# A scan kernel on one core: another order of the side work within a scan step

## The chip, the core and the metric

The kernel runs on one core of one Trainium2 chip. Its time is device time in microseconds (us): 9555.74 is the median of three runs of the kernel before (9555.18 to 9558.28). The engines are TensorE (PE, matmuls and transposes), VectorE (DVE), ScalarE (ACT), GpSimd (POOL) and SyncE (SP), which issues the DMAs. Each works through its own instructions in order and waits for the others by semaphores.

## The reference

Two parts follow each other. The first is a context phase and four Mamba layers over sixteen sequences of 512 positions (shape cut to what matters; `D` 256, inner width `DI` 512, 16 states per channel):

```
def mamba_block(x, ...):
    xi, z = split(x @ in_proj)
    xi = silu(causal depthwise conv with 4 taps of xi + cb)
    dt, Bm, Cm = split(xi @ x_proj)
    dt = softplus(dt @ dt_proj + dtp_b)
    dA  = exp(dt[..., None] * A)
    dBu = dt[..., None] * Bm[:, :, None, :] * xi[..., None]
    h_t = dA_t * h_(t-1) + dBu_t            # the scan, 512 channels x 16 states
    y_t = sum over the 16 states of h_t * C_t
    y = (y + xi * Dp) * silu(z)
    return y @ out_proj
for l in range(4):
    h = h + mamba_block(rmsnorm(h, norm_w[l]), ...)
h = rmsnorm(h, final_norm_w)
```

The second part is one cross-attention layer with 16 heads over a context of 64 positions and an MLP. The change doesn't touch it. Everything is float32.

## The kernel before

A first phase ("pre") runs the context positions through the four layers: 8 scan steps with tables of their own (`PRE_...`), untouched. Then a loop of four blocks of four sequences runs. Each block has 16 scan steps, one for each layer and sequence (step n is layer n // 4, sequence n % 4), and then the attention part.

**A scan step.** The inner width is 4 groups c of 128 channels; with 16 states each that is 64 rows g of the scan, each a 128 x 512 `tensor_tensor_scan` on DVE (L912). A *unit* v is a pair of rows, so a step has units 0 to 31; a *quad* w is two units, four scans. Each engine has a `body(ph, n)` that walks over v:

- PE: first the jobs that a table puts at unit v, then `sum_pair` (L453: adds two finished products of an earlier unit to the accumulator bank, as transposing matmuls; before, of unit v-3; at the first pair of a group also the skip transposes, L448), and at odd v `make_input` (L436), the *refill*: 16 small matmuls that write the inputs of the next quad into the four input banks. The refill waits for `state_ready`, that is until the fourth scan of the quad in work has read them. There is one set of input banks.
- ACT: the decays dA of unit v+3 (L672, two exponentials into a ring of 8), each behind the scan that frees its ring slot, then the events of unit v. `ye..` events (eviction of y, L683) come first.
- DVE: the two scans of unit v, then the events of unit v. All DVE events stand at odd v, in the gap while PE refills.
- POOL: the product of unit v (state times C, L1139), which waits for the two scans of v, then the events of unit v (`dtx`, L1160: dt times x). At units 24, 26, 28 and 30 it also builds the diagonals for the next step (L1148).

**The side work** is what makes the operands of the next step and finishes the last: `sq`, `ms`, `rstd` (L695 to L700, with two activation table loads), `norm0/1` (L922, they write xn); `xi0` to `xi3` and `z0` to `z3` (PE L478, L483; ACT evicts at L719 and L733); three `tap` operations per group (DVE L940); `silu_x` and `silu_z` (L736 to L748); `xp` (L489), `bT` (L493), `dt0` to `dt3` (L499) with the softplus pieces on ACT (L769 to L779) and DVE (`q` L946, `less` L951, `ndt` L957); `dtx` on POOL and `dxT` on PE (L504), which turns it for the refill; `yt` (L509), `gate` (L962), `out0/1` (L516) and `res` (L967). The tables `MAIN_PE`, `MAIN_ACT`, `MAIN_ACT_FIRST`, `MAIN_DVE` and `MAIN_POOL` say at which unit each is issued and for which step (the number beside the name is added to n). A name with ".0" is one k part of a job.

**Banks.** Jobs on PE go into three banks of PSUM; `MAIN_BANK` gives each job its bank. A job waits until the job before it on the same bank has been read by ACT or DVE.

Of the kernel before, what the change touches and what calls it, by code (L numbers as in the profile page):

```python
# [1374 lines left out]
```

## Time and profile before

| | us |
|---|---|
| median of 3 runs | 9555.74 |
| the profiled execution | 9558.28 |
| its span, first to last instruction | 9556.5 |
| busy: PE, DVE, POOL, ACT | 7775.7, 7480.0, 6237.7, 5965.1 |
| mean granted clock of PE | 0.928 |

Reading it: busy times are shares of one execution, averaged over stages that have different limits. A timeline row has the start (us from the span's start), the time until the last of its merged instructions ends, engine, line, shapes and count; in brackets is the idle time ahead of it and what ended it. An fp32 matmul stands in the trace as two instructions, so `make_input` is x32 there. PE's matmuls are pipelined and their ends modelled: what a job takes is best read from its start to the start of the next. "PEclk" is the granted clock as a share of 2.4 GHz: 1.00 is 2.4 GHz, 0.50 is 1.2 GHz.

### The profile page before, as it was taken

Reading aid. Unit: us, or ns where it says so; the run is one execution under the profiler, and the core shown is the slowest. Engines: PE = TensorE matmul, PEld = TensorE weight load, DVE = VectorE, ACT = ScalarE, POOL = GpSimd, SP = SyncE. Lnnn points to the kernel's source line nnn. Section 1 sums busy time; section 2 is a strip of 40 time slices with the busy share of each in tenths; the row PEclk is TensorE's granted clock in tenths of the full one; section 3 lists DMA queues with packets and bytes.
Section 4 is the critical chain, followed back from the end, with each engine's and each line's share of the span. In section 5 each row is a group of like instructions: output and inputs, shape, how many; then the busy total and the mean of one; then the engine's idle time right before and its main releaser. Section 6 shows DMA issues by size and latency. Waiting matters only on the chain.

```text
span 9556.5 us, 188920 instructions
## 1 busy us (share of the span) xinstructions
PE 7775.7 (81%) x67488; PEld 5259.5 (55%) x67488; DVE 7480.0 (78%) x7810; ACT 5965.1 (62%) x9236; POOL 6237.7 (65%) x3268
## 2 busy tenths in 40 slices
PE   7888688888877788888878788888878788888878
PEld 4555455555553455555554455555554455555544
DVE  5777599999974499999973599999973599999962
ACT  5666477777743477777743577777742577777732
POOL 5777478777761277778751377877751477777840
PEclk8888899999988899999988899999989899999989
DMA  1111111111110111111100111111100111111100
GB/s 57 47 47 41 37 45 55 43 40 47 53 33 3 42 57 42 43 42 58 39 33 5 53 47 39 43 54 46 40 33 6 57 43 39 56 46 41 39 33 9
DMA packets 132797, 390.11 MB, mean 41 GB/s; under 512 B 49520, under 2 KB 77620, under 8 KB 94984
## 3 DMA queue, kind: packets, MB, share of 16 engines
q1 hardware_dynamic: 131848, 377.73, 11.1%
q8 instruction: 562, 9.21, 0.4%
q14 instruction: 387, 3.17, 0.1%
HBM read 364.45 MB, written 13.24 MB: 40 GB/s over the span
## 4 chain that ended last, share of the span: by engine, by line
POOL 45%; issue 27%; PE 11%; DVE 3%; ACT 2%; POOLq 1%; DMA 0%; SPq 0%; DVEq 0%; ACTq 0%
POOL arena L1139 40%; PE ps L539 6%; POOL arena L1160 3%; PE ps L620 2%; POOL arena L1148 2%; DVE arena L1080 1%; DVE arena L1071 1%; ACT arena L824 1%; PE ps L586 1%; PE ps L615 0%; POOLq L1135 0%; PE ps L516 0%; PE ps L483 0%; PE ps L478 0%; DVE arena L1084 0%
## 5 line engine op out<-in xcount | busy, mean ns | idle before, releaser
L1139 POOL TENSOR_TENSOR arena<-arena 128x1024 f32<-128x1024 f32 x2304 | 5433.4, 2364 | 1489.8 <-DVE arena L912 1451.5
L912 DVE TENSOR_TENSOR_SCAN arena<-arena,ps 128x512 f32<-128x512 f32 x4608 | 5491.2, 1254 | 726.5 <-PE ps L436 536.3
L672 ACT ACTIVATE arena<-arena,rate 128x512 f32<-128x512 f32 (+1 forms) x4608 | 3130.2, 716 | 1100.4 <-DVE arena L912 1094.8
L453 PEld LDWEIGHTS ps<-csts,arena 128*128 128x128 f32 x18432 | 2186.4, 146 | 564.3 <-issue 456.8
L453 PE MATMUL ps<-csts,arena 128*128 128x128 f32 x18432 | 2442.4, 282 | 25.3 <-POOL arena L1139 25.1
L436 PE MATMUL ps<-arena 32*128 32x128 f32 x36864 | 1406.0, 290 | 923.4 <-DVE arena L912 912.2
L436 PEld LDWEIGHTS ps<-arena 32*128 32x128 f32 x36864 | 1177.8, 192 | 1192.9 <-DVE arena L912 1086.0
L478 PE MATMUL ps<-arena 128*128 128x512 f32 x1152 | 683.2, 727 | 251.7 <-DVE arena L922 182.6
L1160 POOL TENSOR_TENSOR arena<-arena 128x512 f32<-128x512 f32 x288 | 366.8, 1274 | 790.6 <-DVE arena L957 776.9
L483 PE MATMUL ps<-arena 128*128 128x512 f32 x1152 | 596.3, 635 | 19.5 <-DVE arena L957 13.0
L539 PE MATMUL ps<-arena 128*128 128x512 f32 (+2 forms) x1152 | 563.8, 646 | 31.7 <-ACT arena L884 16.3
L516 PE MATMUL ps<-arena 128*128 128x512 f32 x1152 | 556.9, 610 | 4.4 <-DVE arena L962 4.4
L1178 POOL TENSOR_TENSOR arena<-arena 128x512 f32<-128x512 f32 x128 | 133.4, 1043 | 595.2 <-DVE arena L1074 595.2
L478 PEld LDWEIGHTS ps<-arena 128*128 128x128 f32 x1152 | 233.6, 223 | 500.6 <-DVE arena L922 199.6
L940 DVE SCALAR_TENSOR_TENSOR ps<-arena,ps 128x512 f32<-128x512 f32 x576 | 429.3, 745 | 97.1 <-ACT ps L726 91.2
L539 PEld LDWEIGHTS ps<-arena 128*128 128x128 f32 (+1 forms) x1152 | 240.8, 218 | 372.3 <-issue 349.1
L1106 DVE COPY arena<-ps 128x256 f32<-128x256 f32 x64 | 27.2, 425 | 476.9 <-PE ps L620 476.9
L788 ACT ACTIVATE arena<-arena,Dall 128x512 f32<-128x512 f32 x288 | 207.1, 719 | 290.7 <-POOL arena L1160 290.7
L824 ACT ACTIVATE arena<-ps 128x512 f32<-128x512 f32 (+1 forms) x252 | 137.8, 586 | 383.4 <-PE ps L539 313.9
L499 PE MATMUL ps<-arena 33*128 33x512 f32 x576 | 337.7, 669 | 23.2 <-DVE arena L957 23.2
L1148 POOL TENSOR_TENSOR arena<-csts,arena 128x512 f32<-128x512 f32 x288 | 301.7, 1049 | 74.7 <-ACT arena L764 74.7
L683 ACT ACTIVATE arena<-ps 128x512 f32<-128x512 f32 x288 | 170.3, 591 | 282.4 <-PE ps L453 282.3
(102 smaller groups left out, 7583.8 us busy)
## 6 DMA issues: line engine op xcount, KB each, us to landing
arena<-c_rows SPq DMA_DIRECT2D x288, 1024.0 KB, 4.7
arena<-ip_x SPq DMA_DIRECT2D x20, 512.0 KB, 3.7
arena<-ip_z SPq DMA_DIRECT2D x20, 512.0 KB, 4.1
arena<-op_w SPq DMA_DIRECT2D x20, 512.0 KB, 3.8
hT<-xT SPq DMA_DIRECT2D x16, 512.0 KB, 5.2
arena<-w SPq DMA_DIRECT2D x8, 1024.0 KB
out<-arena SPq DMA_DIRECT2D x64, 128.0 KB, 1.7
arena<-xp_w SPq DMA_DIRECT2D x20, 160.0 KB, 2.4
```

The source lines that it names most:

```text
L436: i = nc.tensor.matmul(o, dtxT[rows, c, b, :], diagB[rows, quad, b, :].rearrange("p (i s) -> p i s", s=Q), start=True, stop=True)
L453: i = nc.tensor.matmul(acc[:, b * P:(b + 1) * P], hs[:, place(n, v) + s, b * P:(b + 1) * P], eye, start=False, stop=(v + 1) % CU == 0 and ...
L478: i = nc.tensor.matmul(o, ipx[:, k, c * P:(c + 1) * P], xn[:, k, :], start=k == 0, stop=k == KD - 1)
L483: i = nc.tensor.matmul(o, ipz[:, k, c * P:(c + 1) * P], xn[:, k, :], start=k == 0, stop=k == KD - 1)
L516: i = nc.tensor.matmul(o, opw[:, k, c * P:(c + 1) * P], zs[:, m % ZS, k, :], start=k == 0, stop=k == KI - 1)
L539: last = nc.tensor.matmul(o, lhs, rhs, start=i == 0, stop=i == len(parts) - 1)
L672: nc.scalar.activation(o, i, ACT.Exp, scale=rate[:, ph.layer(n), g:g + 1]).then_inc(decay.sem, 1)
L912: nc.vector.tensor_tensor_scan(hs[:, place(n, v) + g % 2, :], dA[:, g % RING, :], quad[:, g % Q::Q], init[:, n % 2, g:g + 1] if ph.main() ...
L940: i = nc.vector.scalar_tensor_tensor(o, w, taps[:, c, k:k + 1], acc_c, ALU.mult, ALU.add)
L1139: nc.gpsimd.tensor_tensor(hs[:, a:a + 2, :], hs[:, a:a + 2, :], Crep[:, 2 * pair:2 * pair + 2, :], ALU.mult).then_inc(prod.sem, 1)
L1148: nc.gpsimd.tensor_tensor(diagB[:, quad, :, :].rearrange("p b (i s) -> p b i s", s=Q), minus32.unsqueeze(1).unsqueeze(3).broadcast_to(shap ...
L1160: nc.gpsimd.tensor_tensor(dtx, dt[:, c, :], xs[:, m % 2, c, :], ALU.mult).then_inc(dtx_ready.sem, 1)
```

## The change

Only the main tables and what goes with them change; the work is the same.

1. The tables give other units. On PE `xi3` goes from unit 0 to 2; `z3` from 19 and 20 to 8; all four parts of `xp` stand at 8 and 9 (before 8 to 10); `out0` at 10, 11 (before 11, 12); `dxT3` at 13 (before 16); `ms` at 18 (before 22, 23); `xi0`, `xi1`, `xi2` at 25, 28, 31 (before 26, 28, 30). ACT's `sq` and `rstd` go from 21 and 24 to 15 and 19, DVE's `norm0` and `norm1` from 25 to 21 and 23, POOL's `dtx2` from 26 to 28. `dtx3` stays at 12. Some jobs get another bank.
2. PE sums unit v-2 and not v-3, and the y evictions stand one unit earlier.
3. In the main phase `silu_z` of step n comes ahead of `silu_x` of step n+1, both between one pair of table loads, and one semaphore counts both.

```
-MAIN_PE = {0: [("xi3", 1)], 2: [("z0", 1)], 4: [("z1", 1)], 5: [("dt3", 0)], 6: [("z2", 1)], 7: [("yt3", -1)],
-           8: [("xp.0", 1), ("xp.1", 1)], 9: [("xp.2", 1)], 10: [("xp.3", 1)], 11: [("out0.0", -1), ("out0.1", -1)],
...
+MAIN_PE = {2: [("xi3", 1), ("z0", 1)], 4: [("dt3", 0), ("z1", 1)], 6: [("yt3", -1), ("z2", 1)],
+           8: [("xp.0", 1), ("xp.1", 1), ("z3", 1)], 9: [("xp.2", 1), ("xp.3", 1)], 10: [("out0.0", -1), ("out0.1", -1)],
...
-        silu_x, silu_z = Count(sem("silu_x_done"), 1), Count(sem("silu_z_done"), 1)
+        silu = Count(sem("silu_done"), 2)
...
-                    to, w = ahead(ph, n, v - (3 if ph.main() else 2))
+                    to, w = ahead(ph, n, v - 2)
...
+                elif name == "silu_z":
+                    if ph.main():
+                        nc.scalar.preload_act_table_set(SILU)
+                    for k in (3,) if ph.main() else (1, 2, 3):
+                        await_read_of(act, ph, m, f"z{k}")
+                    nc.scalar.activation(zs[:, m % ZS, :, :], zs[:, m % ZS, :, :], ACT.Silu).then_inc(silu.sem, 1)
+                    if not ph.main() or m + 1 == ph.steps:
+                        nc.scalar.preload_act_table_set(LOG_EXP)
                 elif name == "silu_x":
-                    nc.scalar.preload_act_table_set(SILU)
+                    if not ph.main() or m == 0:
+                        nc.scalar.preload_act_table_set(SILU)
                     await_read_of(act, ph, m, "xi3")
...
-                    dve.wait_ge(silu_z.sem, silu_z.at(ph, m, 1))
+                    dve.wait_ge(silu.sem, silu.at(ph, m, 2))
```

In the changed kernel PE's lines have a number one lower (L435 is the refill, L452 the sum, L488 `xp`, L482 z, L503 `dxT`). What PE does between the refill after unit 7 and the one after unit 9, in a steady step, before:

```order
L436 MATMUL ps<-arena 128x32x4 x16
L467 REGISTER_ALU
L487 REGISTER_ALU
L489 MATMUL ps<-arena 80x512 x2
L450 REGISTER_ALU
L453 MATMUL ps<-csts,arena 128x128 x8
L489 MATMUL ps<-arena 80x512
L450 REGISTER_ALU
L453 MATMUL ps<-csts,arena 128x128 x8
L431 REGISTER_ALU
L436 MATMUL ps<-arena 128x32x4 x16
```

And in the changed kernel, in the same place:

```order
L435 MATMUL ps<-arena 128x32x4 x16
L486 REGISTER_ALU
L488 MATMUL ps<-arena 80x512 x2
L466 REGISTER_ALU
L482 MATMUL ps<-arena 128x512 x2
L449 REGISTER_ALU
L452 MATMUL ps<-csts,arena 128x128 x8
L488 MATMUL ps<-arena 80x512 x2
L449 REGISTER_ALU
L452 MATMUL ps<-csts,arena 128x128 x8
L430 REGISTER_ALU
L435 MATMUL ps<-arena 128x32x4 x16
```

The fourth part of `xp` and the whole of `z3` have come between the two refills. PE from the end of unit 11's refill to the refill after unit 13, before (`yt0`, a sum, `bT`, a sum; ahead of these stand two parts of `out0`):

```order
L509 MATMUL ps<-csts,arena 128x128 x4
L450 REGISTER_ALU
L453 MATMUL ps<-csts,arena 128x128 x8
L467 REGISTER_ALU
L493 MATMUL ps<-csts,arena 128x80 x4
L450 REGISTER_ALU
L453 MATMUL ps<-csts,arena 128x128 x8
L431 REGISTER_ALU
L436 MATMUL ps<-arena 128x32x4 x16
```

The changed kernel there (`bT`, `dt0`, a sum, `dxT3`, a sum):

```order
L492 MATMUL ps<-csts,arena 128x80 x4
L466 REGISTER_ALU
L498 MATMUL ps<-arena 128x512
L449 REGISTER_ALU
L452 MATMUL ps<-csts,arena 128x128 x8
L501 REGISTER_ALU
L503 MATMUL ps<-csts,arena 128x128 x4
L449 REGISTER_ALU
L452 MATMUL ps<-csts,arena 128x128 x8
L430 REGISTER_ALU
L435 MATMUL ps<-arena 128x32x4 x16
```

`dxT3` (L503, with its register instruction L501) now stands ahead of this refill. DVE's events in the gap after unit 25, before (`less2`, `norm0`, `ndt2`, `norm1`):

```order
L950 REGISTER_ALU
L951 SCALAR_TENSOR_TENSOR ps<-arena,ps 128x512
L919 REGISTER_ALU
L921 ISA
L922 SCALAR_TENSOR_TENSOR arena<-hT,arena,ps 128x512
L955 REGISTER_ALU
L957 SCALAR_TENSOR_TENSOR arena<-ps,arena 128x512
L922 SCALAR_TENSOR_TENSOR arena<-hT,arena,ps 128x512
```

In the changed kernel this is the gap after unit 21 (`less1`, `norm0`, `ndt1`); `norm1` follows in the gap after 23, and the gap after 25 holds `q2` alone:

```order
L950 REGISTER_ALU
L951 SCALAR_TENSOR_TENSOR ps<-arena,ps 128x512
L919 REGISTER_ALU
L921 ISA
L922 SCALAR_TENSOR_TENSOR arena<-hT,arena,ps 128x512
L955 REGISTER_ALU
L957 SCALAR_TENSOR_TENSOR arena<-ps,arena 128x512
```

## Rows read from the trace of the kernel before

**Rows 1.** The page: busy time by engine, and DVE's busy tenths in 40 slices
```profile
PE 7775.7 (81%) x67488; PEld 5259.5 (55%) x67488; DVE 7480.0 (78%) x7810; ACT 5965.1 (62%) x9236; POOL 6237.7 (65%) x3268
...
DVE  5777599999974499999973599999973599999962
```

**Rows 2.** Windows (header names the columns): one step, and a block's end
```profile
core 0: us, PE busy (x) PEld busy (x) DVE busy (x) ACT busy (x) POOL busy (x), PEclk, DMA share, GB/s
4108.77:4214.60 105.83, 88.54 (x889) 62.05 (x888) 97.08 (x97) 76.96 (x120) 84.16 (x41) 0.97 0.13 47
...
2822.55:3258.99 436.44, 339.93 (x1030) 172.84 (x1030) 152.42 (x257) 137.19 (x226) 43.59 (x41) 0.86 0.09 32
```

**Rows 3.** DVE's waits in that step: us in total, times, longest
```profile
DVE arena L912 <- PE ps L436: 5.9, 8, 2.0
```

**Rows 4.** Timeline of DVE: units 6 and 7, units 8 and 9
```profile
start us, us, engine line op out<-in xcount [idle before <-releaser]
4128.12 4.79 DVE L912 TENSOR_TENSOR_SCAN arena<-arena,ps 128x512 f32<-128x512 f32 x4
...
4134.30 4.79 DVE L912 TENSOR_TENSOR_SCAN arena<-arena,ps 128x512 f32<-128x512 f32 x4 [0.80 <-PE ps L436]
```

**Rows 5.** Timeline of DVE after units 25 and 27
```profile
4184.00 4.79 DVE L912 TENSOR_TENSOR_SCAN arena<-arena,ps 128x512 f32<-128x512 f32 x4 [0.80 <-PE ps L436]
4190.28 0.70 DVE L951 SCALAR_TENSOR_TENSOR ps<-arena,ps 128x512 f32<-128x512 f32 x1 [1.49 <-ACT ps L779]
...
4192.80 4.79 DVE L912 TENSOR_TENSOR_SCAN arena<-arena,ps 128x512 f32<-128x512 f32 x4
...
4201.54 4.80 DVE L912 TENSOR_TENSOR_SCAN arena<-arena,ps 128x512 f32<-128x512 f32 x4 [1.98 <-PE ps L436]
```

**Rows 6.** Window there, columns as in rows 2; then PE's timeline
```profile
4192.00:4196.00 4.00, 3.06 (x4) 1.41 (x5) 4.00 (x5) 1.20 (x2) 0.86 (x2) 0.50 0.65 264
...
4192.94 3.73 PE L478 MATMUL ps<-arena 128*128 128x512 f32 x4 [2.70 <-DVE arena L922]
```

**Rows 7.** Timeline of ACT at rstd
```profile
4185.97 1.28 ACT L695 ACT_TABLE_LOAD   x1
...
4189.16 0.58 ACT L700 ACTIVATE ps<-ps 128x512 f32<-128x512 f32 x1
```

**Rows 8.** Timeline of PE, units 0, 8 to 11
```profile
4108.45 1.98 PE L478 MATMUL ps<-arena 128*128 128x512 f32 x4
4110.27 1.91 PE L453 MATMUL ps<-csts,arena 128*128 128x128 f32 x16
...
4132.97 1.17 PE L436 MATMUL ps<-arena 32*128 32x128 f32 x32 [1.66 <-DVE arena L912]
4134.07 1.94 PE L489 MATMUL ps<-arena 128*80 128x512 f32 x4
4135.85 1.04 PE L453 MATMUL ps<-csts,arena 128*128 128x128 f32 x8
4136.73 1.02 PE L489 MATMUL ps<-arena 128*80 128x512 f32 x2
...
4142.05 1.88 PE L516 MATMUL ps<-arena 128*128 128x512 f32 x4
4143.77 0.60 PE L448 MATMUL ps<-csts,arena 128*128 128x128 f32 x4
...
4145.39 1.17 PE L436 MATMUL ps<-arena 32*128 32x128 f32 x32 [0.15 <-DVE arena L912]
```

**Rows 9.** Timeline of POOL, then of PE, after unit 13
```profile
4149.25 2.38 POOL L1139 TENSOR_TENSOR arena<-arena 128x1024 f32<-128x1024 f32 x1 [1.47 <-DVE arena L912]
4151.59 1.26 POOL L1160 TENSOR_TENSOR arena<-arena 128x512 f32<-128x512 f32 x1
...
4151.57 1.17 PE L436 MATMUL ps<-arena 32*128 32x128 f32 x32 [0.47 <-DVE arena L912]
```

**Rows 10.** Timeline of PE in the block's last step, after unit 9
```profile
4876.50 2.09 PE L436 MATMUL ps<-arena 32*128 32x128 f32 x32 [3.11 <-DVE arena L912]
```

More of the change, by code:

```diff
@@ L45 @@
             "xp": 1, "yt1": 0, "bT": 1, "yt2": 1}
-MAIN_BANK = {"xi0": 2, "xi1": 1, "xi2": 2, "xi3": 0, "z0": 1, "z1": 1, "z2": 1, "z3": 2, "dt3": 2, "yt3": 0, "xp": 1,
-             "out0": 0, "bT": 1, "yt0": 2, "dt0": 2, "out1": 1, "dxT3": 0, "dt1": 0, "dxT0": 1, "dt2": 0, "ms": 1,
-             "dxT1": 2, "yt1": 1, "yt2": 0, "dxT2": 0}
+MAIN_BANK = {"xi0": 2, "xi1": 1, "xi2": 2, "xi3": 0, "z0": 1, "z1": 1, "z2": 1, "z3": 1, "dt3": 2, "yt3": 0, "xp": 0,
+             "out0": 1, "bT": 0, "dt0": 2, "dxT3": 0, "yt0": 0, "out1": 1, "dt1": 0, "ms": 2, "dxT0": 1, "yt1": 1,
+             "dt2": 0, "dxT1": 1, "yt2": 0, "dxT2": 0}
 PARTS = {"ms": KD, "xi": KD, "z": KD, "xp": KI, "out": KI}
@@ L70 @@
 PRE_POOL = {0: [("dtx2", 0)], 2: [("dtx3", 0)], 28: [("dtx0", 1)], 30: [("dtx1", 1)]}
-MAIN_PE = {0: [("xi3", 1)], 2: [("z0", 1)], 4: [("z1", 1)], 5: [("dt3", 0)], 6: [("z2", 1)], 7: [("yt3", -1)],
[6 rows of a table removed]
-MAIN_ACT_FIRST = {3: [("yev3", -1)], 11: [("yev0", 0)], 19: [("yev1", 0)], 27: [("yev2", 0)]}
-MAIN_ACT = {1: [("xi3", 1)], 3: [("z0", 1)], 5: [("z1", 1)], 6: [("dt3", 0), ("silu_x", 1), ("z2", 1), ("silu_z", 0)],
[4 rows of a table removed]
+MAIN_PE = {2: [("xi3", 1), ("z0", 1)], 4: [("dt3", 0), ("z1", 1)], 6: [("yt3", -1), ("z2", 1)],
[5 rows of a table added]
+MAIN_ACT_FIRST = {2: [("yev3", -1)], 10: [("yev0", 0)], 18: [("yev1", 0)], 26: [("yev2", 0)]}
+MAIN_ACT = {0: [("xi2", 1)], 3: [("xi3", 1), ("z0", 1)], 5: [("dt3", 0), ("z1", 1)], 6: [("silu_z", 0), ("silu_x", 1)],
[4 rows of a table added]
 MAIN_DVE = {1: [("tap12", 1), ("tap20", 1)], 3: [("tap21", 1), ("tap22", 1)], 5: [("tap30", 1), ("tap31", 1), ("tap32", 1)],
[4 rows of a table removed]
[4 rows of a table added]
             31: [("tap10", 2), ("tap11", 2)]}
-MAIN_POOL = {12: [("dtx3", 0)], 18: [("dtx0", 1)], 22: [("dtx1", 1)], 26: [("dtx2", 1)]}
+MAIN_POOL = {12: [("dtx3", 0)], 18: [("dtx0", 1)], 22: [("dtx1", 1)], 28: [("dtx2", 1)]}
 class Phase:
@@ L293, in program @@
         diag_ready = Count(sem("diag_ready"), CQ, 1024)
-        counts = [input_ready, decay, state, kept_state, prod, summed, y_out, normed, xi_out, silu_x, silu_z, soft, skip,
+        counts = [input_ready, decay, state, kept_state, prod, summed, y_out, normed, xi_out, silu, soft, skip,
                   tapped, maxed, lessened, dtx_ready, diag_ready]
@@ L486, in job @@
                         pe.wait_ge(xpw_loaded, ph.layers(m) * 16)
-                        pe.wait_ge(silu_x.sem, silu_x.at(ph, m, 1))
+                        pe.wait_ge(silu.sem, silu.at(ph, m, 1))
                     for k in parts:
@@ L733, in event @@
                     nc.scalar.activation(zs[:, m % ZS, c, :], job_bank(ph, name), ACT.Copy).then_inc(read_of(ph, name), 1)
+                elif name == "silu_z":
[6 more added lines that the diff above has]
+                        nc.scalar.preload_act_table_set(LOG_EXP)
                 elif name == "silu_x":
-                    nc.scalar.preload_act_table_set(SILU)
+                    if not ph.main() or m == 0:
+                        nc.scalar.preload_act_table_set(SILU)
                     await_read_of(act, ph, m, "xi3")
-                    nc.scalar.activation(xs[:, par, :, :], xs[:, par, :, :], ACT.Silu).then_inc(silu_x.sem, 1)
-                    if ph.main() and m == 0:
+                    nc.scalar.activation(xs[:, par, :, :], xs[:, par, :, :], ACT.Silu).then_inc(silu.sem, 1)
+                    if ph.main():
                         nc.scalar.preload_act_table_set(LOG_EXP)
-                elif name == "silu_z":
-                    if ph.main() and m + 1 == ph.steps:
-                        nc.scalar.preload_act_table_set(SILU)
-                    for k in (2, 3) if ph.main() else (1, 2, 3):
-                        await_read_of(act, ph, m, f"z{k}")
-                    nc.scalar.activation(zs[:, m % ZS, :, :], zs[:, m % ZS, :, :], ACT.Silu).then_inc(silu_z.sem, 1)
-                    nc.scalar.preload_act_table_set(LOG_EXP)
                 elif name == "xp":
```

25 rows, old and new, of tables (MAIN_ACT, MAIN_DVE, MAIN_PE) are left out of this document.

## Prediction

> **What bounds the kernel now.** The page first [rows 1]: PE 81%, DVE 78%, POOL 65%, ACT 62% of the span, and no engine full over the whole of it. The slices show why: DVE stands at 9 tenths in four plateaus (the scan steps of the four blocks) and at 3 to 7 elsewhere, so the shares are averages over different stages. Only the plateaus use the changed tables. One steady step, from the first scan of one step to that of the next [rows 2], is 105.83 us, with DVE busy 97.08 and the clock at 0.97. It is one of 13 alike in each block.
>
> Next, whom DVE waits for in that step [rows 3]: PE's input matmuls (line 436), 5.9 us in 8 waits. The timeline of DVE shows the beat [rows 4]: four scans take 4.79, then come the one to four "events" of that odd unit, then the next four. The input bank is single: PE can refill it only when the fourth scan has ended, so between two quads there is a gap that is the larger of two things. With one or two events it is PE's chain (start 0.06 after the scan's end, 1.17 of matmul, hand-over): 1.39 after unit 7 (4128.12 + 4.79 to 4134.30), and 1.38 to 1.45 elsewhere. With three events of some 0.70 each it is DVE itself: 2.1. Sixteen quads of 4.79 are 76.7 us; the gaps are the other 29.1. The change cannot touch the scans; the whole question is the sum of the sixteen gaps.
>
> Fourteen of the gaps of before are at that floor. Two are not [rows 5]: the gap after unit 25 is 4.01 (four events, and `less2` waits 1.49 for ACT, which is held by the two table loads of `rstd`), and the gap after unit 27 is 3.95, of which 1.98 is waiting for PE. PE had idled 2.70 (it waits for `norm1` before `xi0`), the granted clock was at 0.50, its lower level of 1.2 GHz, `xi0` took 3.73 where 1.98 is usual, and the refill behind it came late [rows 6].
>
> **What the change removes.** `norm0`, `norm1`, the mean square and the table loads of `rstd` move four to nine units ahead. After unit 25 one event is left, after 27 three: 1.45 + 2.1 = 3.6 for 8.0, so -4.4 us per step. The cover is real: with `ms` at unit 18 and `rstd` at 19, ACT's 3.8 us (4185.97 to the end at 4189.74: two loads of 1.28 and two activations, [rows 7]) end some 3 us before `norm0` at 21, and `xi0` at 25 finds xn written two units before.
>
> **What it adds on DVE.** The events stay 32 per step. Units 17 and 21 now carry three: twice 2.1 for 1.45, +1.3.
>
> **What it adds on PE.** PE works in order: jobs of unit v, the sum of pair v-2, and at odd v the refill. From one refill's start to the next is 6.2 us; 1.10 is the refill itself (4132.97 to 4134.07), two sums take 0.88 each (4135.85 to 4136.73), so 3.3 us of jobs fit between two refills, and what is over delays the scans one for one. From start to start in [rows 8]: xi or z 1.82, half of `xp` 1.78, half of an `out` 1.72. A transposing job or the skip transposes are 0.60 long and count 0.44, since the next job overlaps by 0.16 (as with xi: 1.98 long, 1.82 to the next). The fullest quad of before (units 10 and 11: a quarter of `xp`, half of `out0`, the skips, 0.9 + 1.7 + 0.4 = 3.0) fits, and its refill waits 0.15 for the scan. In the new table:
> - units 2, 3: `xi3`, `z0`, skip: 4.1, over by 0.7.
> - units 8, 9: all of `xp` and `z3`: 2 x 1.78 + 1.82 = 5.4, over by 2.05. Also `xp` has the bank that `gate3` (second event after 7) frees, 0.2 after PE is free, and `z3` waits for ACT to read `z2`, which now stands behind both silus and both table loads, some 0.3. Together +2.6.
> - units 10, 11: all of `out0` and skip: 4.0, over by 0.6.
> - the other quads: 3.2 or less, on time. Slots 0, 1, 20 to 23, 26, 27 are nearly empty, but work cannot be drawn forward over a refill.
>
> **The new wait: dxT3 at unit 13.** PE's `dxT3` moves from unit 16 to 13, ahead of that unit's refill; POOL's `dtx3` stays at unit 12, behind the product of pair 12. In the trace that product starts at 4149.25 (pair 12 is scanned only then), `dtx3` runs 4151.59 to 4152.85, and PE's refill starts at 4151.57 [rows 9]. In the new order the refill comes behind `dxT3` (0.44) and a sum (0.88), both behind 4152.85: at 4154.2. That is +2.6 in one gap. The wait is behind the wait at the head of PE's queue: the refill, and through it every scan, stands there. ACT's eviction of `bT`, which `dxT3` needs too, comes earlier and adds nothing.
>
> At full clock a steady step thus changes by -4.4 + 1.3 + 0.7 + 2.6 + 0.6 + 2.6 = +3.4 us.
>
> **The clock.** In that new wait PE idles 3.9 us in one piece (from the end of pair 10's sum). The rows show an idle stretch of 1.66 with no fall (the refill behind it takes its 1.17, [rows 8]), one of 2.70 with a fall [rows 6], and in the last step one of 3.11, behind which a refill takes 2.09 [rows 10]. So a half-clock spell over a quad with little work costs 2.09 - 1.17 = 0.9. At unit 13, 2.4 us of work sits right behind the idle: between 0 and 2.4, I take 1.4. The emptied quads (0-1, 20-21, 22-23, 26-27), where PE idles 1.6 to 2.9, fall in perhaps half the steps each, at 0 to 1.5; together I take 1.3. Clock: +2.7 (0 to 7). The spell that before has per step is already in the 4.4.
>
> The Trainium skill ("TensorE: Matmul & The Clock Gate", HAM oscillation) counts the penalty of a throttled spell as its duration times one half. By that the 4.00 us at 0.50 in [rows 6] alone cost 2.0; the trace agrees in that `xi0` there lost 3.73 - 1.98 = 1.75, and the rest of the stretch was idle. If each of the two and a half spells that I count cost those 2.0, the clock term would be 5 and not 2.7.
>
> **The other edits.** Merging the two silu semaphores costs nothing: the order silu_z(n), silu_x(n+1) is the order in which they are counted, and x is done some 1 us before `xp` asks. The table loads stay two per step for silu and two for `rstd`. Summing two units late in place of three needs products that POOL finished at the end of the quad before, or 2.4 into the quad for odd pairs; it takes away PE's waits for ACT's y eviction, which are off the path. The head (436 us from the last scan of a block to the first of the next, [rows 2]) runs the same chain in another order: between -5 and +5 us per block, I take 0. The context phase has its own tables and does not change.
>
> **The sum.** Per step 3.4 + 2.7 = +6.1. Steps 1 to 13 of a block: 79. Step 0 (no `out0`, its own half-clock spells already there): +5. Step 14 (no norm and so nothing to gain at 25 and 27): +8.5. Step 15 (no `xp`, only dxT3 and its clock): +4. Block: 96.5, four blocks: +386. The profiled execution took 9558.3 (span 9556.5), 2.5 above the median of 9555.74; 9558.3 + 386 - 2.5 = 9942, so 9940.
>
> **Rivals.**
> 1. *The waits are as computed, the clock does not fall more than before.* For it: the idle of 1.66 leaves the clock alone; against it: 3.9 is longer than any in a step of before. Block: 13 x 3.4 + 4 + 6.7 + 2.6 = 57.5, four: +230, 9786. Chance 0.18.
> 2. *Every thin quad falls.* The 3.11 of the last step is in a step where PE has little to do, and the emptied quads come close to that [rows 10]; against it: in full steps the clock's mean is 0.97 though two quads idle 1.5 and more [rows 2]. Four to five spells, 8.5 per step: 540 over the run, 10095. Chance 0.12.
> 3. *Faster.* The one mechanism: the late norm chain goes and PE's new loads do not decide, because `dxT3` finds its input and the 5.4 us of jobs at 8, 9 overlap with the weight loads better than in the rows. Only -4.4 + 1.3 = -3.1 is left, in 14 steps of 4 blocks: -172, 9384. It decides once the additions on PE are under 3.1 of the 6.5. Against it: that `dtx3` follows a product that cannot start before pair 12 is scanned. Chance 0.04.
> 4. *One of the two large additions is missing* (dxT3 or units 8, 9): +0.8 per step and some clock, +50 to +200, about 9690. Chance 0.06.
> My forecast has 0.60.
>
> A measurement of this kernel tells apart about 0.2%, 19 us. Slower by more: 0.60 + 0.18 + 0.12 + 0.05 = 0.95; within: 0.01; faster: 0.04. The range goes from rival 1 to nearly rival 2: 9765 to 10065.
>
> **What would show it.** In the changed trace: the gap after unit 13 is 4 to 6.4 us, POOL's `dtx3` is what PE's transposes wait for there, and the clock is at 0.50 in or behind it. The gap after unit 9 is about 4.0 with PE busy throughout; after 3 and 11 about 2.1 and 2.0; after 25 1.45 and after 27 2.14, with no wait for ACT left in front of `less2`. The steady step is about 112 us and its scans still 4.79 per quad. The prediction is wrong if the gap after 13 is under 2 us (then `dtx3` was in time), if the gap after 9 is at 1.45 (then jobs overlap more than their starts say), or if gaps 25 and 27 keep their 4 us.

## The result

| | before | after |
|---|---|---|
| median of the runs, us | 9557.01 | 10063.01 |
| lowest and highest | 9555.18 to 9560.45 | 10060.35 to 10065.37 |
| ratio, 95% interval | | 1.0529 [1.0511, 1.0547] |
| span of the profiled execution | 9556.5 | 10057.2 |
| mean granted clock of PE | 0.928 | 0.897 |

The change makes the kernel 5.3% slower, 506 us. The forecast was 9940 with a range of 9765 to 10065: the sign was right and so were the main places, the size was 123 us too small. The time lies 2 us inside the upper end of the range, and nearer to the second rival (10095, a half-clock spell in every thin quad) than to the forecast.

The page after, the rows that answer to [rows 1]: busy time by engine, and DVE's busy tenths.

```profile
PE 8118.1 (81%) x67488; PEld 5503.6 (55%) x67488; DVE 7453.2 (74%) x7810; ACT 6004.4 (60%) x9236; POOL 6231.1 (62%) x3268
...
DVE  5777688888863588888863588888863688888863
```

DVE's busy time has hardly changed (7480.0 before), its plateaus have fallen from 9 tenths to 8. The same work waits longer. (A *spell* below is a stretch in which the granted clock stands at its lower level, 1.2 GHz.) A steady step (the ninth of the second block, as in [rows 2]) by windows; the columns are in the header:

```profile
core 0: us, PE busy (x) PEld busy (x) DVE busy (x) ACT busy (x) POOL busy (x), PEclk, DMA share, GB/s
4293.75:4406.58 112.83, 93.36 (x891) 66.05 (x889) 96.57 (x97) 77.54 (x120) 84.01 (x41) 0.94 0.12 44
```

112.83 us for 105.83, DVE busy 96.57 for 97.08, the clock 0.94 for 0.97. The scans still take 4.79 us per quad. So all of it is in the sixteen gaps. This table has their means over the fourth to thirteenth step of each block (40 steps), each gap from the end of one quad's fourth scan to the start of the next in the timeline of DVE:

| gap after unit | 1 | 3 | 5 | 7 | 9 | 11 | 13 | 15 | 17 | 19 | 21 | 23 | 25 | 27 | 29 | 31 | sum |
|---|---|---|---|---|---|---|---|---|---|---|---|---|---|---|---|---|---|
| before | 1.45 | 1.38 | 2.14 | 1.38 | 1.49 | 1.38 | 1.45 | 1.38 | 1.45 | 1.40 | 1.45 | 1.58 | 3.81 | 3.94 | 1.95 | 1.48 | 29.1 |
| after | 2.16 | 3.42 | 2.14 | 1.38 | 3.84 | 2.02 | 6.08 | 1.39 | 1.69 | 1.85 | 1.76 | 1.91 | 1.87 | 2.08 | 2.17 | 1.48 | 37.2 |

The gap sum grows by 8.1 us per step. From first to last scan a block takes 1815.3 us for 1689.2 (first block; the others 1813.9, 1812.1 and 1815.2), the four together 495 us; the two profiled executions differ by 500.7, the medians by 506. The context phase, the stretches between blocks and the end keep their times within about 4 us each.

**The gap after unit 13.** Timelines of POOL (the product of pair 12, then `dtx3`), of PE (a sum, `dxT3`, a sum, the refill) and of DVE, as in [rows 9]:

```profile
4339.57 2.35 POOL L1139 TENSOR_TENSOR arena<-arena 128x1024 f32<-128x1024 f32 x1 [2.15 <-DVE arena L912]
4341.88 1.27 POOL L1160 TENSOR_TENSOR arena<-arena 128x512 f32<-128x512 f32 x1
...
4338.50 1.09 PE L452 MATMUL ps<-csts,arena 128*128 128x128 f32 x8
4343.20 1.02 PE L503 MATMUL ps<-csts,arena 128*128 128x128 f32 x4 [3.60 <-POOL arena L1160]
4344.02 1.92 PE L452 MATMUL ps<-csts,arena 128*128 128x128 f32 x8
4345.86 1.65 PE L435 MATMUL ps<-arena 32*128 32x128 f32 x32
...
4337.04 4.79 DVE L912 TENSOR_TENSOR_SCAN arena<-arena,ps 128x512 f32<-128x512 f32 x4 [1.47 <-PE ps L435]
...
4347.75 1.28 DVE L912 TENSOR_TENSOR_SCAN arena<-arena,ps 128x512 f32<-128x512 f32 x1 [5.33 <-PE ps L435]
```

PE finishes at 4339.6 and then stands 3.60 for `dtx3`; POOL could not start the product of pair 12 before 4339.57. The refill starts at 4345.86, 4.0 us after the fourth scan's end (4337.04 + 4.79), and DVE waits 5.33. The windows around it (same columns) show what the idle time did to the clock:

```profile
4340.00:4344.00 4.00, 0.80 (x4) 0.80 (x5) 2.42 (x3) 3.33 (x7) 4.00 (x3) 0.94 0.00 0
4344.00:4348.00 4.00, 4.00 (x47) 3.55 (x46) 0.25 (x1) 1.21 (x2) 1.47 (x1) 0.64 0.01 4
```

PE was busy 0.80 of the 4 us up to 4344; in the next 4 us the mean clock is 0.64 of 2.4 GHz, that is mostly the lower level of 1.2, and `dxT3` (1.02), the sum (1.92) and the refill (1.65) take up to twice what they take at full clock: 0.75 (experiments 1 and 4), 1.04 and 1.17.

**The gap after unit 9.** PE between the two refills (in the order of the changed table: half of `xp`, `z3`, a sum, half of `xp`, a sum), then DVE:

```profile
4320.26 1.17 PE L435 MATMUL ps<-arena 32*128 32x128 f32 x32 [0.58 <-DVE arena L912]
4321.51 1.94 PE L488 MATMUL ps<-arena 128*80 128x512 f32 x4
4323.41 1.98 PE L482 MATMUL ps<-arena 128*128 128x512 f32 x4
4325.23 1.04 PE L452 MATMUL ps<-csts,arena 128*128 128x128 f32 x8
4326.11 1.88 PE L488 MATMUL ps<-arena 128*80 128x512 f32 x4
4327.82 1.04 PE L452 MATMUL ps<-csts,arena 128*128 128x128 f32 x8
4328.79 1.17 PE L435 MATMUL ps<-arena 32*128 32x128 f32 x32
...
4321.59 4.80 DVE L912 TENSOR_TENSOR_SCAN arena<-arena,ps 128x512 f32<-128x512 f32 x4 [0.20 <-PE ps L435]
...
4330.19 4.79 DVE L912 TENSOR_TENSOR_SCAN arena<-arena,ps 128x512 f32<-128x512 f32 x4 [3.22 <-ACT arena L671]
```

PE is busy throughout, at full clock. Half of `xp` 1.71 to 1.90 and `z3` 1.82 from start to start, as in [rows 8]; the refill is at 4328.79, 2.4 us behind the scan's end at 4326.39. The refill waits for nothing; it is behind work. (DVE's row names ACT's decays, L671, as the wait that ended last. The refill itself ends at 4329.96, 0.23 ahead of the scan, and experiment 2 shows that it sets the gap.)

**The gaps after units 1 and 3.** PE: a sum that waits for POOL's product, the refill, `xi3`, `z0`, and the next refill:

```profile
4295.88 1.09 PE L452 MATMUL ps<-csts,arena 128*128 128x128 f32 x8 [1.36 <-POOL arena L1139]
4298.60 1.67 PE L435 MATMUL ps<-arena 32*128 32x128 f32 x32 [1.63 <-DVE arena L912]
4300.19 3.13 PE L477 MATMUL ps<-arena 128*128 128x512 f32 x4
4303.16 1.88 PE L482 MATMUL ps<-arena 128*128 128x512 f32 x4
...
4307.15 1.17 PE L435 MATMUL ps<-arena 32*128 32x128 f32 x32
```

and the window around (same columns):

```profile
4298.00:4302.00 4.00, 3.40 (x34) 2.21 (x35) 3.38 (x5) 1.23 (x3) 2.99 (x2) 0.64 0.50 184
```

PE idles 1.36 ahead of the sum and 1.63 ahead of the refill; the clock is at 0.64 in the mean, `xi3` takes 3.13 for 1.98. This quad is over PE's room even at full clock, so nothing is absorbed.

**The gaps after units 25 and 27**, DVE, to be held against [rows 5]:

```profile
4380.22 4.79 DVE L912 TENSOR_TENSOR_SCAN arena<-arena,ps 128x512 f32<-128x512 f32 x4 [1.06 <-PE ps L435]
4384.93 0.67 DVE L946 SCALAR_TENSOR_TENSOR arena<-ps,arena 128x512 f32<-128x512 f32 x1
4386.47 4.80 DVE L912 TENSOR_TENSOR_SCAN arena<-arena,ps 128x512 f32<-128x512 f32 x4 [0.87 <-ACT arena L671]
4391.17 0.68 DVE L951 SCALAR_TENSOR_TENSOR ps<-arena,ps 128x512 f32<-128x512 f32 x1
...
4393.57 3.62 DVE L912 TENSOR_TENSOR_SCAN arena<-arena,ps 128x512 f32<-128x512 f32 x3 [0.47 <-PE ps L435]
```

The 4 us gaps are gone: after 25 one event and 1.46, after 27 three and 2.30. `less2` (L951) no longer waits for ACT.

### The profile page after: what moved, and what is told of

Same layout as the page of the kernel before. It is cut to its first block, busy times and chain, and to the rows that moved or that the text cites. A ratio compares the mean times of both kernels' runs of the same rounds, so it can differ in the third digit from the quotient of the medians.

```text
span 10057.2 us, 188207 instructions
## 1 busy us (share of the span) xinstructions
PE 8118.1 (81%) x67488; PEld 5503.6 (55%) x67488; DVE 7453.2 (74%) x7810; ACT 6004.4 (60%) x9236; POOL 6231.1 (62%) x3268
## 4 chain that ended last, share of the span: by engine, by line
POOL 43%; issue 30%; PE 11%; DVE 3%; ACT 1%; POOLq 1%; DMA 0%; SPq 0%; DVEq 0%; ACTq 0%
POOL arena L1139 39%; PE ps L538 6%; POOL arena L1160 2%; PE ps L619 2%; POOL arena L1148 2%; DVE arena L1080 1%; ACT arena L824 1%; DVE arena L1071 1%; PE ps L585 1%; PE ps L515 1%; PE ps L477 0%; PE ps L614 0%; POOLq L1135 0%; DVE arena L1084 0%; PE ps L616 0%
## 5 line engine op out<-in xcount | busy, mean ns | idle before, releaser
L671 ACT ACTIVATE arena<-arena,rate 128x512 f32<-128x512 f32 (+1 forms) x4608 | 3183.7, 716 | 2032.7 <-DVE arena L912 2025.3
L452 PEld LDWEIGHTS ps<-csts,arena 128*128 128x128 f32 x18432 | 2230.0, 149 | 760.3 <-issue 462.6
L452 PE MATMUL ps<-csts,arena 128*128 128x128 f32 x18432 | 2506.1, 287 | 167.6 <-POOL arena L1139 167.5
L435 PE MATMUL ps<-arena 32*128 32x128 f32 x36864 | 1544.2, 311 | 931.4 <-DVE arena L912 930.9
L435 PEld LDWEIGHTS ps<-arena 32*128 32x128 f32 x36864 | 1305.7, 211 | 1198.8 <-DVE arena L912 1040.9
L482 PE MATMUL ps<-arena 128*128 128x512 f32 x1152 | 564.6, 615 | 6.7 <-ACT arena L732 5.5
L503 PE MATMUL ps<-csts,arena 128*128 128x128 f32 x1152 | 261.3, 363 | 308.5 <-POOL arena L1160 303.3
L477 PEld LDWEIGHTS ps<-arena 128*128 128x128 f32 x1152 | 261.2, 250 | 273.1 <-issue 261.8
L503 PEld LDWEIGHTS ps<-csts,arena 128*128 128x128 f32 x1152 | 181.8, 213 | 377.8 <-POOL arena L1160 305.3
L482 PEld LDWEIGHTS ps<-arena 128*128 128x128 f32 x1152 | 211.0, 197 | 310.8 <-issue 239.0
```

The source lines that it names most:

```text
L435: i = nc.tensor.matmul(o, dtxT[rows, c, b, :], diagB[rows, quad, b, :].rearrange("p (i s) -> p i s", s=Q), start=True, stop=True)
L452: i = nc.tensor.matmul(acc[:, b * P:(b + 1) * P], hs[:, place(n, v) + s, b * P:(b + 1) * P], eye, start=False, stop=(v + 1) % CU == 0 and ...
L477: i = nc.tensor.matmul(o, ipx[:, k, c * P:(c + 1) * P], xn[:, k, :], start=k == 0, stop=k == KD - 1)
L482: i = nc.tensor.matmul(o, ipz[:, k, c * P:(c + 1) * P], xn[:, k, :], start=k == 0, stop=k == KD - 1)
L503: i = nc.tensor.matmul(o[:, b * P:(b + 1) * P], dtx[:, b::NB], eye, start=b == 0, stop=b == NB - 1, is_transpose=True)
L671: nc.scalar.activation(o, i, ACT.Exp, scale=rate[:, ph.layer(n), g:g + 1]).then_inc(decay.sem, 1)
```

## The experiments

Each kernel's gaps were read as in the table above. Times are medians; before's own median beside them was 9553.6 to 9556.3.

**1. dxT3 behind the refill.** In `MAIN_PE`:

```
-           13: [("dxT3", 0)], 14: [("yt0", 0), ("out1.0", -1)],
+           14: [("dxT3", 0), ("out1.0", -1), ("yt0", 0)],
```

> The changed kernel with dxT3 moved from unit 13 to 14, behind the refill that follows unit 13, and yt0 put behind out1.0. Theory (PE stood at the head of its queue for POOL's dtx3, and the clock fell in that idle time): the gap after unit 13 goes from 6.1 us (mean of the changed kernel's steps) to 1.4 to 1.7, 4.5 us in each of 64 steps, 290 in all: about 9775. Rival (the half-clock spell has nothing to do with that wait and comes anyway): only the 2.6 us of waiting go, 166 in all, about 9897, and the gap after 13 or the next ones keep about 2 us too much.

Measured: 9775.55 (9768.91 to 9792.07), ratio to before 1.0239 [1.0222, 1.0256]. The gap after 13 is 1.45 in place of 6.08. Timeline of PE there:

```profile
4225.51 1.17 PE L435 MATMUL ps<-arena 32*128 32x128 f32 x32 [1.42 <-DVE arena L912]
4226.85 0.75 PE L503 MATMUL ps<-csts,arena 128*128 128x128 f32 x4 [0.16 <-POOL arena L1160]
```

The refill now starts at once, and `dxT3` waits 0.16 for POOL behind it. The one line is worth 287 us, 57% of the loss. The rival falls: the half-clock spell belonged to the wait. (After 15 the gap is 2.01, since that quad got `dxT3` too: 0.6 of the 4.6 went there.)

**2. Half of z3's matmul left out**, which shortens the quad of units 8 and 9:

```
+                    if c == 3 and ph.main():
+                        parts = [1]
```

> The changed kernel with half of z3's matmul left out in the main phase (one k part of two), so 0.9 us less PE work between the refills of units 7 and 9. Theory (that quad is over PE's room, and what is over delays the scans one for one): the gap after 9 falls from 3.84 to 2.9, 0.9 us in 15 steps of 4 blocks, 55 in all: 10008. Rival (the gap is set by ACT, which reads z2 and xp late behind both silus): the gap after 9 stays within 0.2 of 3.84 and the time at 10055 to 10065.

Measured: 9956.97, one run. PE, `xp`, the halved `z3`, and the refill:

```profile
4282.97 1.94 PE L490 MATMUL ps<-arena 128*80 128x512 f32 x4
4284.88 1.12 PE L484 MATMUL ps<-arena 128*128 128x512 f32 x2
...
4289.40 1.17 PE L435 MATMUL ps<-arena 32*128 32x128 f32 x32
```

The gap after 9 is 2.99 for 3.84: what is taken from PE there comes off the gap one for one, as the theory says; the rival (ACT) would have left it. But the time fell by 106 and not by 55. The other half is in gaps that have nothing to do with `z3`: after 3 it is 2.98 for 3.42, after 1 1.94 for 2.16, after 25 and 23 0.3 and 0.5 less, and after 13 and 19 0.2 and 0.5 more. The trace's record of the granted clock shows why: of the 40 steps, spells fall on the gap after 23 in 4 (24 in the changed kernel), after 25 in 3 (23), after 19 in 33 (16). What makes them fall elsewhere is not shown. So the total time of one such experiment can be off by 50 us from what its edit does, and the gaps have to be read one by one.

**3. The norm chain late again.** `ms` at 22, `xi0` at 26; `sq` at 21, `rstd` at 24; and on DVE:

```
-            21: [("less1", 1), ("norm0", 2), ("ndt1", 1)], 23: [("norm1", 2), ("gate1", 0)], 25: [("q2", 1)],
+            21: [("less1", 1), ("ndt1", 1)], 23: [("gate1", 0)], 25: [("q2", 1), ("norm0", 2), ("norm1", 2)],
```

> The changed kernel with sq, ms, rstd, norm0, norm1 and xi0 put back to about where they stood before (sq 21, ms 22, rstd 24, both norms after unit 25, xi0 at 26). Theory (the early norm chain is worth the 4.4 us per step that the prediction gave it): gaps after 25 and 27 go back to about 3.5 and 4, less 0.65 for the three events that leave the gap after 21: +3.9 us in 14 steps of 4 blocks, +220, about 10280. Rival (with PE's new loads the chain would no longer be what decides, so the gain was never there): 10040 to 10100.

Measured: 10191.57, one run: +129, between the two. The gaps after 25 and 27 are 3.98 and 3.10, together 3.1 more than in the changed kernel; 1.15 came back in the gaps after 1, 21 and 23 (0.43, 0.31, 0.41). The early chain does gain, about 3.1 us at these two gaps with the spells in them. That the gap after 27 is 3.10 and not before's 3.94 goes for the most part with the earlier sums: experiment 7, with them alone, has 3.30.

**4. PE kept busy in its idle time.** Matmuls of constants, whose results are overwritten by the next job of the bank: 1.35 us of them in unit 0 and in 1, 2.7 in 13 ahead of `dxT3`, 1.35 in 23, 2.25 in 26 and 27.

```
+                if name[:4] == "fill":
+                    target, rel = {"A": ("xi3", 1), "B": ("dxT3", 0), "C": ("dt2", 1), "D": ("xi1", 2)}[name[4]]
+                    if not scans(ph, m - rel):
+                        return
+                    pe.wait_ge(read_of(ph, target), bank_free(ph, m, target))
+                    for _ in range(int(part[0])):
+                        nc.tensor.matmul(job_bank(ph, target)[:, 0:256], ones_x, csts[:, 0:256], start=True, stop=True)
+                    return
```

> The changed kernel with extra matmuls of constants, read by nobody, that keep PE busy in its idle time of units 0 and 1, 13, 23, 26 and 27; they are written into a bank that the next job overwrites. PE has up to 7 us more work per step. Theory (what is over the full-clock sum, some 4.7 us per step, is PE at half clock after idle time): the granted clock in steady steps rises to 0.99 or 1.00, the gap after 1 goes from 2.2 to 1.45, after 3 from 3.4 to 2.1, after 13 from 6.1 to 4.1, and the step from 113.9 to about 109.3: -270 in all, 9795. Rival (the gaps are waits for POOL and ACT, and the clock only goes with them): the time does not fall, and with more work on PE it rises above 10063.

Measured: 9794.77 (9789.63 to 9799.47), ratio 1.0254 [1.0236, 1.0271]. With 9 us more work on PE in each step the kernel is 268 us faster than the change. PE in unit 13: the extra matmuls, `dxT3`, a sum, the refill; then the window of that step:

```profile
4231.06 2.86 PE L471 MATMUL ps<-csts 128*128 128x256 f32 x12 [0.81 <-ACT arena L776]
4233.87 0.75 PE L515 MATMUL ps<-csts,arena 128*128 128x128 f32 x4
4234.46 1.04 PE L456 MATMUL ps<-csts,arena 128*128 128x128 f32 x8
4235.42 1.17 PE L439 MATMUL ps<-arena 32*128 32x128 f32 x32
```

```profile
4186.03:4295.32 109.29, 97.26 (x929) 69.08 (x928) 96.47 (x96) 77.29 (x120) 84.05 (x41) 0.98 0.13 45
```

`dxT3` still comes late (its wait is now filled, it is not shorter), but it, the sum and the refill are at full speed again: 0.75, 1.04, 1.17. The gaps: after 1 1.45, after 3 2.05, after 13 4.45, after 9 unchanged at 3.85; the sum is 32.47. So 4.8 of the 8.1 us per step come off when PE is kept busy. It is not yet all that the clock costs: in 24 of the 40 steps a spell still falls on the gap after 19 (2.54 for 1.38 in the others), in a few on those after 13, 21 and 23. After 13, 37 of 40 steps have no spell, and the gap is 4.34 there: `dtx3` and `dxT3` alone, 2.9 over before.

**5. Both together**: `dxT3` at 14 and the extra matmuls (without those at 13).

> The changed kernel with both: dxT3 at 14, and extra matmuls of constants in units 0, 1, 23, 26 and 27. Theory (the two losses are separate): the gap after 13 at 1.45 and after 1 and 3 at 1.45 and 2.05, sum of gaps 32.4 less 1.7 less up to 0.5: 9650 to 9680. Rival (with dxT3's wait gone the falls of the clock at 1 and 3 were its echo): nothing below 9760.

Measured: 9595.08, one run, sum of the gaps 29.26. The window of ten steady steps (the fourth to thirteenth of the second block):

```profile
3586.85:4646.19 1059.34, 930.77 (x9162) 662.42 (x9161) 964.71 (x961) 769.22 (x1191) 840.47 (x401) 1.00 0.13 46
```

No spell is left in these steps: the gaps of this kernel are those of full clock. The two are separate (the rival falls); it went 55 us lower than expected, because the gap after 19, which the first experiment had left at 2.34, came to 1.38 with them. What is left over before is PE's work in the gaps after 3, 9, 11 and 15 (2.06, 3.84, 2.02 and 2.02) and 0.5 for the two more gaps with three events, and it just cancels the gain of the norm chain. That the kernel is still 39 us above before comes for the most part from the last two steps of each block (4.4 and 2.7 us longer).

**6. All the other edits, without the tables.** The tables of before, with sums two units late, y evictions at 2, 10, 18 and 26, one silu semaphore, and in ACT's table:

```
-            6: [("dt3", 0), ("silu_x", 1), ("z2", 1), ("silu_z", 0)],
+            6: [("dt3", 0), ("silu_z", 0), ("silu_x", 1), ("z2", 1)],
```

> The kernel before with its own tables of units, but with everything else of the change: sums two units late (with the y evictions at 2, 10, 18, 26), silu_z ahead of silu_x between one pair of table loads, one silu semaphore. Theory (these edits are off the path): the gaps stay as before, 9545 to 9570. Rival (they have a share in the loss: z2 is then evicted behind both silus, 3 us later, and odd sums wait for POOL): a new wait in the gaps after 7 to 11, 0.5 us or more per step, 9590 or more.

Measured: 9736.04 (9732.96 to 9739.24), ratio 1.0191 [1.0177, 1.0205]. The theory falls. ACT (table load, silu_z, silu_x, and `z2`'s eviction behind the second table load), then PE's `xp`:

```profile
4191.96 1.28 ACT L736 ACT_TABLE_LOAD   x1
4193.26 1.91 ACT L739 ACTIVATE arena<-arena 128x2048 f32<-128x2048 f32 x1
4195.07 1.89 ACT L747 ACTIVATE arena<-arena 128x2048 f32<-128x2048 f32 x1
...
4198.28 0.60 ACT L733 ACTIVATE arena<-ps 128x512 f32<-128x512 f32 x1
...
4199.00 3.33 PE L489 MATMUL ps<-arena 128*80 128x512 f32 x4 [1.47 <-ACT arena L733]
```

silu_x ends at 4196.96, while the refill of unit 7 still runs (4196.36 to 4197.53), so `xp` has its input in time. What it waits for, 1.47 us, is its bank: in before's table `xp` has the bank of `z2`, and `z2` is read from 4198.28 to 4198.88, now behind both silus and both table loads. `xp` then runs at half clock, 3.33 for 1.94. The gap after 9 is 3.96 for 1.49 (4.13 in the 36 steps with a spell there, 2.39 in the 4 without), and the one after 31 is 2.37 for 1.48. That is the first half of the rival. In the changed kernel `xp` is on another bank, which `gate3` reads; it starts at 4321.51, 1.28 us before ACT reads `z2`. So there the same order of the silus holds back only `z3`, by about 0.1.

**7. One of them alone: sums two units late.**

```
-                    to, w = ahead(ph, n, v - (3 if ph.main() else 2))
+                    to, w = ahead(ph, n, v - 2)
```

> The kernel before with one edit alone: PE sums two units late and the y evictions stand at 2, 10, 18, 26; tables, silu order and semaphores are as before. The run before this with all the edits took 9736, and its trace shows xp waiting for silu_x, which stands behind silu_z. Theory (the silu order alone makes that loss): 9545 to 9565, gap after 9 at 1.45. Rival (the later sums of odd pairs have a share, through PE's idle time and the clock): 9580 or more.

Measured: 9557.39 (9547.22 to 9571.64), ratio 1.0002 [0.9993, 1.0011]. Neutral; the gap after 9 is 1.49, and the second half of the rival (odd sums) falls. So by difference the 180 us of experiment 6 come from the silu order and the place of `z2`'s eviction behind it (the single semaphore was not run by itself). Neutral is the sum only: the gap after 27 falls from 3.94 to 3.30, and those after 19, 25 and 31 grow by 0.24, 0.17 and 0.34.

**8. The clock in the kernel before.** Extra matmuls, 1.8 us at unit 24 and 2.25 ahead of `xi0` at 26.

> The kernel before with nine extra matmuls of constants, read by nobody, per step: four ahead of dxT1 at unit 24, five ahead of xi0 at unit 26, where PE waits for norm1. Theory (of the 3.95 us after unit 27, 2.5 are PE at half clock after that idle time): the gap after 27 falls to 1.45 to 1.9, the gap after 25 stays at 3.8 to 4.0 (four events and ACT's wait), -2.3 us in 14 steps of 4 blocks: 9425. Rival (the gap after 27 is xi0 starting late behind norm1 and would be there at full clock): it stays over 3 and the time at 9540 to 9560.

Measured: 9594.20 (9587.85 to 9600.46), ratio 1.0042 [1.0027, 1.0058]. Nothing gained: the extra work could start only when its bank was read and so held `xi0` back by 1.3 us, and in 23 of the 40 steps a spell fell on the gap after 23 (5 before; 2.50 for 1.58 in the mean). The run does not tell the theories apart.

**9. The same with two matmuls in place of five** ahead of `xi0`.

> As the run with nine extra matmuls in the kernel before, but with two in place of five ahead of xi0, since in that run the five held xi0 back by 1.3 us (85.5 for 84.2 in the step) and so hid the answer. Theory now (of the 2.5 us over the floor after unit 27 about half is the half clock, half is xi0 behind norm1): gap after 27 at 2.6 to 2.8; 9485 if no spell falls elsewhere, and about 9540 if one falls on the gap after 23 as in that run. Rival 1 (all of it is the clock): gap after 27 at 1.45 to 1.9. Rival 2 (none is): 3.7 or more.

Measured: 9551.53 (9543.40 to 9555.55), ratio 0.9997 [0.9987, 1.0007]. The mean gap after 27 is 2.76, as expected, but it is a mean of unlike steps, from 2.20 to 5.04. In a step without a spell there, as in 30 of the 40 (DVE's quads of units 26 and 27 and of 28 and 29, PE's skip transposes between them, then the window):

```profile
4189.29 4.79 DVE L922 TENSOR_TENSOR_SCAN arena<-arena,ps 128x512 f32<-128x512 f32 x4
...
4196.28 4.79 DVE L922 TENSOR_TENSOR_SCAN arena<-arena,ps 128x512 f32<-128x512 f32 x4 [0.96 <-PE ps L438]
...
4193.49 0.66 PE L450 MATMUL ps<-csts,arena 128*128 128x128 f32 x4 [0.77 <-ACT arena L693]
```

```profile
4189.00:4196.00 7.00, 6.23 (x64) 4.55 (x62) 6.32 (x7) 4.41 (x9) 5.44 (x4) 1.00 0.45 153
```

the gap is 4196.28 - 4194.08 = 2.20 at a clock of 1.00. So of the 3.95 in [rows 5], 1.45 is the floor, 1.75 is the half clock, and 0.75 is the chain at full clock: `xi0` behind `norm1`, and behind it a wait of 0.77 for ACT's eviction of y (L693) ahead of the skip transposes. The gain was lost again in the gap after 23 (2.39 in the mean, a spell in 17 of 40 steps): the spell was moved, not removed. Why it moves to an earlier gap is open.

**10. The early norm chain with PE's work spread.** The change's edits, with this table and its banks:

```
MAIN_PE = {0: [("xi3", 1)], 2: [("z0", 1)], 4: [("dt3", 0), ("z1", 1)], 6: [("yt3", -1), ("z2", 1)],
           8: [("xp.0", 1), ("xp.1", 1)], 9: [("xp.2", 1)], 10: [("xp.3", 1), ("z3", 1)],
           12: [("yt0", 0), ("bT", 1), ("out0.0", -1)], 13: [("out0.1", -1)],
           14: [("dt0", 1), ("out0.2", -1)], 15: [("out0.3", -1)],
           16: [("out1.0", -1), ("out1.1", -1), ("dxT3", 0)], 17: [("out1.2", -1)], 18: [("out1.3", -1), ("dt1", 1)],
           20: [("dxT0", 1), ("ms", 2)], 22: [("dt2", 1)], 24: [("dxT1", 1)], 26: [("yt1", 0), ("xi0", 2)],
           28: [("yt2", 0), ("xi1", 2)], 30: [("xi2", 2), ("dxT2", 1)]}
```

(`sq` at 15, `rstd` at 20, `norm0` after 23, `norm1` first after 25. The other tables go with it: DVE's other events stand mostly where they were before the change, so that the gaps after 17 and 21 have two again, `dtx2` is back at unit 26, and `yt0` has another bank.)

> The change's early norm chain with PE's jobs spread so that no quad has more than the 3.3 us that fit between two refills, and dxT3 at 16 as before: xi3 0, z0 2, dt3 and z1 4, yt3 and z2 6, xp 8 to 10, z3 10, out0 12 to 15, dt0 14, out1 16 to 18, dt1 18, ms 20, dt2 22, xi0 and yt1 26. Theory (the gaps follow from PE's load per quad and DVE's events per gap): all gaps at 1.4 but 2.1 after 5, 1.8 after 25, 1.95 after 29, sum 24.3 for 29.1 of before, so -4.8 us in 14 steps of 4 blocks: -270, 9285, and with a half-clock spell in the thin quads of units 22 to 25 in most steps (0.9 to 1.8 each) 9340 to 9390. Rival (the early norm chain brings nothing, since the change had it and lost): 9500 or more.

Measured: 9343.72 (9339.09 to 9346.29), ratio 0.9778 [0.9763, 0.9793]: 2.2% faster than before, as expected, and the rival falls. One spell was not expected: in 28 of the 40 steps one falls on the gap after 5 (3.27 for 2.14). The window of a steady step:

```profile
4020.83:4122.80 101.97, 87.70 (x889) 62.66 (x888) 96.92 (x97) 76.52 (x120) 84.06 (x41) 0.98 0.14 49
```

**11. And with 1.35 us of extra matmuls in each of the units 23 and 24.**

> The same with six extra matmuls of constants, read by nobody, in the thin quads of units 22 to 25. Theory (idle PE time there lets the clock fall): gaps after 23 to 27 without half-clock refills, 9285 to 9310, and below the one without them. Rival (no spell falls there, or the extra work delays refills): within 20 us of it or above.

Measured: 9306.66 (9301.61 to 9309.31), ratio 0.9740 [0.9725, 0.9755], the fastest kernel of this study. Its step:

```profile
4010.51:4111.69 101.18, 88.76 (x901) 63.46 (x900) 96.91 (x96) 76.28 (x120) 84.06 (x41) 1.00 0.14 49
```

101.97 and 101.18 us; the clock 0.98 and 1.00. The gap sums are 25.7 and 25.0 for 29.1 before. The time is as expected, 37 us below experiment 10, and the rival falls, but only 0.3 of the 0.76 us per step are in the filled stretch (gaps after 23 to 27); 0.44 are in the gap after 5, where a spell now falls in 13 steps and not in 28 (mean 2.49 for 2.93). Why that gap follows is open.

## Why the prediction came out as it did

- **DVE is bound by PE's refill, one gap per quad.** Right: scans unchanged, all of the loss in the gaps.
- **Removed: gaps after 25 and 27, -4.4 us.** Right at full clock: in steps without a spell there the two are 1.49 and 1.75, 3.24 for 7.75, so -4.5. In the mean they are 3.95, -3.8; the rest is the clock's. Not all of it is the norm chain's, as the prediction has it: the earlier sums take part (experiment 7).
- **Two more gaps with three events, +1.3.** Too large: 1.69 and 1.76, +0.55. The 2.1 came from the gap with three `tap` events; the events here (L951, L967, L957, L922) start 0.58 to 0.65 apart, and three of them fit nearly under the refill.
- **PE over its room, +0.7 after 3, +2.6 after 9, +0.6 after 11.** Right at full clock: 2.05 (+0.67), 3.85 (+2.4), 2.02 (+0.6) in experiment 4; experiment 2 shows it one for one. The 2.6 counted 0.3 for `z2`'s eviction that took only about 0.1.
- **dxT3 at unit 13, +2.6.** Right in place and cause (the trace above, experiment 1); 4.34 in steps without a spell, +2.9.
- **Full-clock sum +3.4.** Too large by 1.0. The changed kernel's gaps in steps without a spell add up to 31.5 (those after 13 and 29, where every step has a spell, taken from experiment 4), +2.4; experiment 5, which has no spell at all, gives the same when its gaps after 13 and 15 are put at 4.34 and 1.39. Most of the 1.0 is the three-event gaps (0.75) and the gap after 9 (0.2).
- **The clock, +2.7.** This is the term that was mis-sized most: 37.2 - 31.5 = 5.7 us per step. At unit 13 I took 1.4 and it is 6.08 - 4.34 = 1.7. All thin quads together I took for 1.3, in half the steps, and they cost 4.0: a spell falls on the gaps after 1 and 3 in 39 of 40 steps and costs 0.7 and 1.4 in the mean, and on those after 19, 23, 25 and 27 in 16 to 25 steps, 1.9 with the one after 29. The emptied quad of units 0 and 1 stands right before the overfull one of 2 and 3, which has no room to absorb a loss. The steady step has 4.0 separate spells on average: that is the second rival's mechanism (every thin quad falls, four to five spells, 8.5 us per step for the 8.1 measured), to which I gave 0.12. The total came within 123 us because the full-clock sum was 1.0 too large where the clock was 3.0 too small. That is luck.
- **One reading behind the clock term was wrong.** I took [rows 6] as a fall after 2.70 us of idle. Windows just ahead of it, the clock third from the end, and PE's refill there:

```profile
4188.00:4190.00 2.00, 1.15 (x32) 1.10 (x32) 0.79 (x1) 1.99 (x3) 2.00 (x3) 0.91 0.00 0
4190.00:4192.00 2.00, 0.24 (x7) 0.00 (x0) 1.72 (x3) 2.00 (x5) 2.00 (x1) 0.50 0.00 0
...
4188.85 1.40 PE L436 MATMUL ps<-arena 32*128 32x128 f32 x32 [2.33 <-DVE arena L912]
```

The clock is down before that idle begins (4190.25), so the fall came after an idle of 2.33. The thin quads of the new table, idle for 1.6 to 2.9, were that much nearer to it than I thought.
- **The page's rule.** The Trainium skill ("TensorE: Matmul & The Clock Gate", HAM oscillation) takes half of a throttled spell as lost. Since the clock is at one of two levels, the time at the lower one is twice (1 - clock) of the span: 10057.2 x 0.103 x 2 = 2072 us after and 9790.8 x 0.061 x 2 = 1194 in experiment 4. Half of the difference is 439; measured were 268. For this change the rule is an upper bound, as part of each spell lies on idle time. The 5 us per step that the prediction worked out by that rule are nearer to the measured 5.7 than my 2.7, but also by luck: it counted two and a half spells of 4.00 us, 10 us at the lower level, where a steady step has 17.7 (from the trace's record of the granted clock, mean of the 40 steps), and each of these costs 5.7 / 17.7 = 0.32 and not 0.5.
- **The other edits cost nothing.** For PE's earlier sums this holds in total (experiment 7), though the waits for ACT's y eviction were not all off the path: one of 0.77 stands in the chain of the gap after 27. Of the silu order it holds in the changed kernel alone, where `xp` has another bank than `z2`; with before's tables and banks it costs 180 us (experiments 6 and 7). The step argued from silu_x being done in time, which it is in both, and did not look at who reads `xp`'s bank.
- **The steps at the ends, +5, +8.5 and +4.** Step 0 +3.4, step 14 +13.2, step 15 +3.8, and steps 1 to 13 +103.3 for 79. Over four blocks steps 1 to 13 are 97 us and step 14 is 19 us more than forecast, and step 0 is 6 us less.
- **The head, -5 to +5 per block.** 435.4, 437.3 and 437.6 us between the blocks for 436.4, 436.5 and 434.1: inside the bounds, 3 us in all.
